# VectorE multiplies the output projection by the gate ahead of gelu's low halves; the exponential's table is loaded behind the third eviction

**Trace summary.** The page is one execution under the profiler, slowest core; times in us unless marked ns, Lnnn a source line. Parts: engine busy times, 40 slices in busy tenths (PEclk is TensorE's granted clock), DMA queues, the critical chain, the costliest instruction groups (busy, mean ns, idle before and its releaser), DMA issues. The chain is left out here.

```text
span 4478.2 us, 124730 instructions
## 1 busy us (share of the span) xinstructions
PE 4131.2 (92%) x46329; PEld 3534.8 (79%) x46329; DVE 3626.3 (81%) x7651; ACT 2290.5 (51%) x3893; POOL 1113.3 (25%) x2051
## 2 busy tenths in 40 slices
PE   6764899999999999999999999999999999999998
PEld 4653788888888887888888888877888888888886
DVE  5775888988889897777777777789888888888885
ACT  1212555555555555555555555555555555555553
POOL 1002222222222232322222222223222222222222
PEclk7576999999999999999999999999999999999999
DMA  3101111011110111111111110111110111010110
GB/s 81 23 1 56 31 28 32 25 32 29 30 32 25 32 42 51 38 28 32 27 30 32 28 32 25 32 44 54 27 28 26 28 26 30 24 33 22 33 26 22
DMA packets 124773, 142.33 MB, mean 32 GB/s; under 512 B 16974, under 2 KB 120308, under 8 KB 124640
## 3 DMA queue, kind: packets, MB, share of 16 engines
q1 hardware_dynamic: 124496, 140.27, 12.0%
q10 hardware_dynamic: 144, 0.22, 0.0%
HBM read 111.40 MB, written 29.06 MB: 31 GB/s over the span
## 5 line engine op out<-in xcount | busy, mean ns | idle before, releaser
L1024 DVE TENSOR_REDUCE mx<-S 128x4 f32<-128x1024 f32 x768 | 903.1, 1217 | 167.5 <-PE S L1266 160.1
L759 ACT ACTIVATE pT<-S 128x1024 f32<-128x1024 f32 x768 | 745.5, 1023 | 368.6 <-PE S L1294 368.6
L707 ACT ACTIVATE hf<-M 128x512 f32<-128x512 f32 (+1 forms) x480 | 266.6, 556 | 738.3 <-DVE hl L1015 387.4
L621 POOL TENSOR_SCALAR hh<-hf 128x512 fp32r<-128x512 f32 (+1 forms) x480 | 280.7, 585 | 833.2 <-ACT hf L707 785.4
L1294 PE MATMUL S<-qT,kT 32*128 32x256 f32 x9216 | 424.1, 295 | 17.7 <-ACT pT L759 14.7
L1307 PE MATMUL A<-pT,V 128*32 128x256 f32 x6144 | 412.0, 386 | 25.3 <-ACT pT L759 25.3
L1294 PEld LDWEIGHTS S<-qT,kT 32*128 32x128 f32 x9216 | 327.6, 184 | 88.7 <-issue 46.9
L1201 PE MATMUL A<-wqkv_hi,xh 128*128 128x288 f32 x1152 | 282.6, 327 | 108.2 <-DVE x L1071 90.3
L1346 PE MATMUL M<-xh,w_hi 128*128 128x256 f32 x1728 | 364.6, 292 | 1.2 <-POOL xh L595 1.2
L1385 PE MATMUL M<-w_lo,hh 128*128 128x288 f32 x1728 | 352.6, 303 | 0.0
L1346 PE MATMUL M<-xh,w_lo 128*128 128x256 f32 x1728 | 344.5, 280 | 0.0
(11 more groups left out here) (246 smaller groups left out, 9786.3 us busy)
## 6 DMA issues: line engine op xcount, KB each, us to landing
mid<-xbo SPq DMA_DIRECT2D x64, 288.0 KB, 4.0
xld<-mid SPq DMA_DIRECT2D x64, 288.0 KB, 3.8
xa<-mid SPq DMA_DIRECT2D x64, 288.0 KB, 3.6
gA<-gates SPq DMA_DIRECT2D x96, 144.0 KB, 3.4
gM<-gates SPq DMA_DIRECT2D x96, 144.0 KB, 3.7
xld<-in_x_dram SPq DMA_DIRECT2D x32, 288.0 KB, 3.9
xa<-in_x_dram SPq DMA_DIRECT2D x32, 288.0 KB, 3.5
out_dram<-xbo SPq DMA_DIRECT2D x32, 288.0 KB, 2.2
```

The source lines that it names most:

```text
L621: pool.tensor_scalar(hh[:, 2 * f:2 * f + m, :].rearrange("p m c -> p (m c)"), hf[:, f % 3, 0:m * T], 1.0, 0.0, ALU.mult, ALU.add).then_inc ...
L707: act.activation(hf[:, f % 3, 0:c], MBANK[f % 2][:, 0:c], gelu(n)).then_inc(s["m_hf"], 1)
L759: act.activation(pT[:, g % 2, 2 * h:2 * h + 2, :], S[:, 2 * h:2 * h + 2, :], ACT.Exp, scale=float(HD) ** -0.5).then_inc(s["a_ex"], 1)
L1024: dve.tensor_reduce(mx[:, p, :, :], S[:, r:r + 2, :].rearrange("p a (t k) -> p a t k", t=NT), AX.X, ALU.max).then_inc(s["a_mx"], 1)
```

**Timings so far.**

| | us |
|---|---|
| median of 3 runs | 4482.74 (4481.85 to 4483.5) |
| the profiled execution, device time | 4479.91 |
| its span | 4478.2 |
| PE busy | 4131.2 (92%) |
| DVE busy | 3626.3 (81%) |
| ACT busy | 2290.5 (51%) |
| POOL busy | 1113.3 (25%) |

**Computes.**

```python
xn = _ln(x) * (1 + sc_msa[:, None, :]) + sh_msa[:, None, :]
qkv = xn @ w_qkv + b_qkv
# layers 0 and 2 also normalise q and k per head
attn = softmax(einsum('bhqd,bhkd->bhqk', q, k) * HD ** (-0.5))
o = einsum('bhqk,bhkd->bhqd', attn, v) @ w_proj + b_proj
x = x + g_msa[:, None, :] * o                  # multiply and add: the change reorders these
xn2 = _ln(x) * (1 + sc_mlp[:, None, :]) + sh_mlp[:, None, :]
h = gelu(xn2 @ w1 + b1)                        # its high and low halves feed the next product
x = x + g_mlp[:, None, :] * (h @ w2 + b2)
# behind layer 2
z = einsum('btn,nd->btd', x, U)
x_rot = x + einsum('btd,nd->btn', z @ R - z, U)
```

**Change tried.** On VectorE the function `A_x1`, which did multiply, add and statistics for one half of the tokens and then for the other, is cut in three. Both multiplies now stand ahead of `M_hl(m, 1)`, both adds between `M_hl(m, 1)` and `M_hl(m, 2)`, both statistics where all of it stood. On ScalarE the load of the exponential's table moves from ahead of the first q, k, v eviction to behind the third.

```diff
@@ scalar slot
-                if p is not None:
-                    load_table(p, 0, ACT.Exp)
                 if nxt is not None:
                     A_qkv(nxt, 0)
                 if turns:
                     R_z(d)
                 if nxt is not None:
                     A_qkv(nxt, 1)
                 if turns:
                     R_y(d)
                 if nxt is not None:
                     A_qkv(nxt, 2)
+                if p is not None:
+                    load_table(p, 0, ACT.Exp)
+                if nxt is not None:
                     A_qkv(nxt, 3)
@@ vector
-            def A_x1(n):
+            def A_x1_mult(n):
                 for i in range(NT):
                     wait(dve, "a_pr", n, i + 1)
                     dve.tensor_tensor(x1[:, i, :], ABANK[i][:, 0:D], gA[:, :], ALU.mult).then_inc(s["a_prd"], 1)
+
+            def A_x1_add(n):
+                for i in range(NT):
                     wait(dve, "a_prd", n, i + 1)
                     dve.tensor_tensor(x1[:, i, :], x1[:, i, :], xa[:, i, :], ALU.add).then_inc(s["a_x1"], 1)
+
+            def A_x1_stats(n):
+                for i in range(NT):
                     wait(dve, "a_x1", n, i + 1)
                     constant_wait(dve)
                     dve.bn_stats(stM[:, i, :], x1[:, i, :]).then_inc(s["m_bn"], 1)
@@ vector slot
+                if a is not None:
+                    A_x1_mult(a)
                 if m is not None:
                     M_hl(m, 1)
+                if a is not None:
+                    A_x1_add(a)
+                if m is not None:
                     M_hl(m, 2)
                 if a is not None:
-                    A_x1(a)
+                    A_x1_stats(a)
```

**Predicted.** PE was taken to bound the kernel, 92% busy. 31 us from layers 0 and 1 plus 33 us from layer 2 made 64 us; a little taken off for other waits gave 4424 us, range 4405 to 4456.

**After the run.** The kernel now needs 2.3% less time.

The changed kernel takes 4378.58 us (median of 4 runs, 4375.98 to 4380.62), the kernel before 4482.84 us in the same comparison: ratio 0.9768, 95% interval 0.9754 to 0.9783, so 104 us faster.

What follows compares the result with a forecast made beforehand.

Steps and rivals of the forecast that it cites:

- PE sets the pace: Whole kernel: PE bounds it, 92% busy and nearly gapless in the steady slots.
- its one regular gap: PE's q, k, v product waiting for VectorE's gate multiply: 90.3 us over 95 waits, 0.9 us a slot.
- the first eviction: Layer 2: the 1.28 us table load no longer stands before the eviction that keeps PE waiting 0.54 us.
- The gain at the multiply: Layer 1's timeline: multiply first ends near 2011.8, PE goes on at about 2012.0 instead of 2012.96, 0.9 us gained.
- The step that failed: Layers 0 and 1: maxima before score group 3 end perhaps 0.15 us earlier, as VectorE's work is only reordered.
- giveback of 0.4 us: Layers 0 and 1: PE, 0.9 us ahead, waits 0.4 at score group 3; net 0.5 us a slot, 31 us.
- waits elsewhere: VectorE is 90% busy in layer 0, so a little was taken off for waits that turn up elsewhere.
- score group 3 is where a gain can be lost: Layers 0 and 1: score group 3, starting at 2018.07, needs maxima ending at 2017.64, so part is given back.
- a net 1.05 us a slot: Layer 2: multiply gain less the gelu 4 loss, plus the table load's move; over 31 slots 33 us.
- The wait for gelu 4: Layer 2: the rotation's first transposes need gelu 4, 0.9 us later; PE loses about 0.4 of the 0.9.
- The way to a slower time: Later low half 1 delays PE's transposes or down product, maxima slip: 0.2 us lost over 94 slots, 4501 us; slower 0.04.

**Why the prediction was right in its direction and too small.**

The main cause of the measured outcome: VectorE's gate multiply kept PE waiting 0.9 us in each slot, 90.3 us in all, ahead of the first q, k, v product, and now comes before PE needs it. PE's idle time in front of the q, k, v and output products fell from 108.2 to 2.7 us; the span fell by 102.1 us. With the multiplies, and the adds that read them, put back behind the two low halves, everything else as changed, the kernel took 4460.94 us (one run), against 4378.58 with them in front.

A slot is one turn of the pipeline. In it PE computes four groups of attention scores, numbered 0 to 3, with the q, k, v products between group 2 and group 3 and behind it; VectorE takes the maxima of each group.

- The forecast that PE sets the pace was right. The wait for the multiply was called its one regular gap; it was the largest. Two smaller ones were regular too: 25.3 us in 96 waits for ScalarE's exponentials, which stayed (24.3 us), and 15.2 us in 28 waits of layer 2 for the first eviction, which the forecast priced apart. The gain at the multiply was put at 0.9 us a slot; the interval from score group 2 to the first q, k, v product fell by 0.97 us, that is, the 0.90 us of idle time and 0.07 us by which the product now begins before the scores' last record ends.
- The step that failed: "VectorE's work is only reordered, so they end perhaps 0.15 us earlier". "They" are VectorE's maxima 4 and 5, of score group 2, for which score group 3 waits. From this 0.4 us of the 0.9 was thought to be given back in layers 0 and 1. VectorE's stretch ahead of those maxima (from the end of maxima 3, eight operations) in fact took 3.40 us in place of 4.05 us, 0.65 us less for the same operations, because an operation that reads what the one right before it wrote starts 0.48 to 0.56 us behind it, and one that doesn't 0.37 us. So nothing was given back: slots of layers 0 and 1 fell by 0.98 us, not by 0.5 us. That is 0.48 us in 62 to 64 slots, 30 us, the greater part of the miss of 45 us: some 25 us for the giveback of 0.4 us that did not come, and 5 us for the gain of 0.97 us in place of 0.9. Another 5 us were taken off for waits elsewhere, which did not come either.
- That score group 3 is where a gain can be lost was right. With the adds moved behind both low halves and each statistics put right behind its add, multiplies still first, the stretch was 0.39 us longer, PE waited 0.27 us for the maxima, a slot of layers 0 and 1 took 39.62 us in place of 39.30 us, and the kernel 4400.68 us. As 0.39 us more work cost 0.32 us, the changed kernel had 0.07 us of slack at this place. Had the stretch kept its 4.05 us, 0.65 less 0.07, some 0.6 us of the 0.98, would have been lost by this reckoning (not run).
- In layer 2 a net 1.05 us a slot was forecast and 1.38 us measured. Three terms, each from the timelines of the two kernels: score group 2 to the first product 0.98 us less (forecast 0.9). The wait for gelu 4 ahead of the rotation's transposes: the interval from the first product to these grew by 0.19 us (1.03 to 1.22), not 0.4, as two multiplies side by side delay the low half by 0.73 us and not 0.9. From the rotation's first product to q, k, v product 2, 0.61 us less (1.42 to 0.81), forecast 0.54, for the first eviction no longer stands behind the table load. The sum of these is 1.40 us. Over 32 slots the 0.33 us are 11 us of the miss.
- The table's move works as forecast: alone it took the kernel to 4465.77 us, ratio 0.9961, all in layer 2 (44.00 to 43.38 us a slot). Beside the early multiply it is worth more. With VectorE's reordering alone, the table loaded where it was, the kernel took 4402.4 us, and layers 0 and 1 were 0.12 us a slot slower than with both: gelu 4 is now later, the table load stood between it and the first eviction, and PE's product 2 started 0.06 us behind that eviction's end.
- The way to a slower time, through the later gelu 4 and POOL's high half 4, did not come about. In the changed kernel the later gelu 4 costs PE the 0.19 us in layer 2. POOL's high half 4 not only started later, but also took 916 ns on average in place of 414 ns, which the forecast did not have; PE had room for both, and none of its steady waits is for it.
- The clue was in the timeline of before: behind the multiply of the first half the add came after 0.49 us and the statistics after 0.56 us more, but the second half's multiply, which reads nothing of these, 0.38 us behind the statistics. Pricing each operation by its spacing in the new order, and not by its old sum, gives six times 0.38 us and two low halves at 0.60 us, 3.48 us, close to the 3.40 us measured.

The Trainium skill, "VectorE: DVE Perf Modes", section "The DRAIN you can't avoid", says of chained copies that a semaphore behind each takes as long as one behind the last, as the pipeline is flushed either way. Taken alone, that would leave the stretch as long as it was in any order. The same section also says that a next operation that is not held starts earlier. This case's traces show both an early start and a price of the chain: 0.37 us from one operation to the next, though each takes 0.44 to 0.46 us, but 0.48 to 0.56 us where it waits for the one right before it. The eight operations took 4.05 us in one order and 3.40 us in the other, and the measurement decides. (Here each dependent operation has its wait as well as its data; the runs don't part the two.)

**What to carry to other kernels.**

Where an in-order engine works for a bound one, put the operation that releases the bound engine first, and then look for the next place where the two meet: an advance is kept only up to the slack there. Interleave chains of dependent operations of one engine; 0.1 to 0.2 us went with each direct dependence removed, and in layers 0 and 1 of this kernel undoing two of them alone cost 0.32 of 0.98 us a slot. A table load belongs where the engine would wait anyway: here, behind the evictions that others wait for.

**What the runs showed of the hardware.**

- VectorE on 128x288 float32: independent operations start 0.365 to 0.38 us apart, although each shows as 0.44 to 0.46 us busy (they overlap); an add behind the multiply that it reads 0.48 to 0.49 us, statistics behind their add 0.54 to 0.56 us. The change lowered VectorE's busy time from 3626.3 to 3580.3 us, and the table's move alone left it at 3627.5 us, so merged busy time holds some of that spacing.
- One other operation between is enough: with the multiplies put back and all pairs apart (both multiplies, both adds, both statistics) the stretch took the same 3.40 us.
- POOL's copy of gelu's high half 4 (128x256, float32) took 414 ns on average before, 916 ns in the changed kernel, and 611 ns with the multiplies first and the adds and statistics behind both low halves. POOL's work is the same in all three, and what VectorE does beside it differs; the cause was not tested.
- The table load took 1.28 us, and the next activation started 1.29 us after it began, the eviction behind that one at 1.40 us. The Trainium skill, "ScalarE: Activation LUTs", section "What ACT_TABLE_LOAD costs", has about 1283 ns for the load, which agrees, and about 1380 ns of drain on top, of which this trace shows nothing ahead of the next activation; the measurement decides.
